# A two-layer decoder: values one unit behind the scores in the grouped attention, and the router's work in pieces in the cross attention

### What is the reference?

```python
x = x + L0_attn(layernorm(x)); x = x + L0_xattn(layernorm(x), ctx)   # causal cross attention, 16 heads of 16
x = x + L0_moe(layernorm(x))                                         # 32 experts, the best 8 of each token
x = x + L1_attn(layernorm(x)); x = x + L1_xattn(layernorm(x), ctx, ctx)   # grouped attention
x = x + L1_ffn(layernorm(x))                                         # block-quantised linear layers

# router of the experts
scores = softmax(logits := x @ wg.T); weights, idx = top_k(scores, 8); weights /= weights.sum()
# L1_attn: Xn = normalised * gamma + beta
QKV = Xn @ W_in + b_in          # so beta @ W_in can be added to b_in once
# grouped attention: 32 query heads, 8 key heads of 8
scores = einsum('bkgsd,bktd->bkgst', qh, kh) / sqrt(8)
out = einsum('bkgst,bktd->bkgsd', softmax(scores), vh)
```

### What was edited?

In the grouped attention TensorE now computes the scores of unit u + 2 first, turns unit u, and then multiplies the values of unit u - 1; VectorE's division follows one unit late as well. ScalarE and TensorE swap the parities in which queries are normalised, turned and copied, and the quantiser's pieces move to other units. In the cross attention the router's VectorE work moves behind the building of the keys, ahead of the residual add, one tile of statistics a step; only the copy of the logits out of PSUM stays ahead of the next unit, and TensorE waits for that copy and not for the choice. Beta's product with W_in moves from the last group of experts to the last cross step, and the mixer's weights are loaded two steps earlier.

```diff
...
                 sp.dma_start(route.wg[:, :], T["L0_ffn_wg"]).then_inc(route.weights, 16)
                 for n in range(2 * NP):
                     it = n // 2
-                    if n == 12:
+                    if n == 10:
                         mixer_w.load(nc, sp)
                     if n >= 2:
                         sp.wait_ge(lows, n - 1)
...
                     if WG <= t < MZ + TG:
                         pe.wait_ge(extra_in, t - WG + 1)
                     if t == LOGITS:
-                        pe.wait_ge(route.less, 1)
+                        pe.wait_ge(lg_in, 1)
                     if t == WEIGHTS:
                         pe.wait_ge(route.wt_in, 1)
+
+                def bias_of_beta(a, n):
+                    for c in range(C):
+                        i = nc.tensor.matmul(score_ps[:, a // 512, 0:n], beta[:, c, :], mixer_w.win[:, c, a:a + n], start=c == 0, stop=c == C - 1)
+                    return i
                 turn_z(0)
                 turn_z(1)
...
                     extra_taken(t - 1)
                     if t + 2 < NT:
                         turn_z(t + 2)
+                    if t == NT - 1:
+                        pe.wait_ge(mzready, TG + 1)
+                        bias_of_beta(512, 256)
                     mix_values(t)
+                    if t == NT - 1:
+                        bias_of_beta(0, 512).then_inc(biased, 1)
                     if t + 2 < NT:
                         make_k(t + 2)
                         make_vq(t + 2)
...
                     dve.wait_ge(highs, n + 1)
                     dve.scalar_tensor_tensor(low, raw, W_SCALE, high, ALU.mult, ALU.subtract).then_inc(lows, 1)
+                def beside(t):
+
+                    if 1 <= t <= TG:
+                        dve.bn_stats(route.st[:, t - 1, :], Xt[:, t - 1, :])
+                    if t == TG:
+                        dve.drain()
+                        route.gather_stats(dve)
+                    if MZ <= t < MZ + TG:
+                        j = t - MZ
+                        if j == 0:
+                            dve.wait_ge(route.rstds, 1)
+                        if j >= 2:
+                            dve.wait_ge(extras, j)
+                        route.norm_tile(dve, mz[:, t % 2, :], Xt, 0, j).then_inc(mzready, 1)
+                    if t == LOGITS + 1:
+                        route.pick(dve)
+                    if t == LOGITS + 2:
+                        route.weigh(dve, 0)
+                    if t == LOGITS + 3:
+                        route.low_z(dve, 0)
+                    if t == NT - 2:
+                        dve.wait_ge(mixer_w.here, 16 * 6)
+                        for c in range(C):
+                            i = dve.tensor_copy(beta[:, c, :], mixer_w.gb[:, 1, c:c + 1].broadcast_to([P, P]))
+                        i.then_inc(mzready, 1)
+                    if t == NT - 1:
+                        dve.wait_ge(biased, 1)
+                        for a, n in ((0, 512), (512, 256)):
+                            b = mixer_w.b_in[:, a:a + n]
+                            dve.tensor_tensor(b, b, score_ps[:, a // 512, 0:n], ALU.add)
+
                 norm_x(0)
                 norm_x(1)
                 tile_stats(dve, Xt, st, mv, range(PT, NT)).then_inc(stats, 1)
...
                 shift(0)
                 for t in range(NT):
-                    if t == LOGITS + 1:
-                        route.choose(dve, 0, turn_ps)
-                    if t == LOGITS + 2:
-                        route.weigh(dve, 0)
                     if t:
                         split_low(t - 1)
-                    if MZ <= t < MZ + TG:
-                        j = t - MZ
-                        if j == 0:
-                            dve.wait_ge(route.rstds, 1)
-                        if j >= 2:
-                            dve.wait_ge(extras, j)
-                        route.norm_tile(dve, mz[:, t % 2, :], Xt, 0, j).then_inc(mzready, 1)
-                    if t == LOGITS + 3:
-                        route.low_z(dve, 0)
+                    if t == LOGITS + 1:
+                        route.take_logits(dve, 0, turn_ps).then_inc(lg_in, 1)
                     if t + 2 < NT:
                         norm_x(t + 2)
                     if t + 1 < NT:
                         shift(t + 1)
-                    if t == TG:
-                        route.find_stats(dve, Xt, 0)
                     norm(t)
                     if t + 2 < NT:
                         build_keys(t + 2)
+                    beside(t)
                     add(t)
                 split_low(NT - 1)
...
                     pe.wait_ge(zready, count(g, 1, 0))
                     turn_tiles(nc, aux_ps[:, :, :], z, K["ident"]).then_inc(turned, 1)
-                def turn_beta():
-                    pe.wait_ge(folded, 1)
-                    pe.wait_ge(wt_in, NG)
-                    for a, n in ((0, 512), (512, 256)):
-                        for c in range(C):
-                            i = nc.tensor.matmul(aux_ps[:, a // 512, 0:n], beta[:, c, :], mixer_w.win[:, c, a:a + n], start=c == 0, stop=c == C - 1)
-                    i.then_inc(biased, 1)
...
                     if t + 2 < NT:
                         build_keys(t + 2)
                     add(t // PT, t % PT)
-                    if t == 4:
-                        qz.deviations(pool, late_stats, 5, slice(0, TG), late_rstds)
-                    if t == 8:
+                    if t in (5, 9, 13):
+                        x = (t - 5) // 4
+                        qz.deviations(pool, late_stats, 5 + x, slice(x * TG, (x + 1) * TG), late_rstds)
+                    if t == 10:
                         qz.relative(pool, 1, 0)
-                        qz.deviations(pool, late_stats, 6, slice(TG, 2 * TG), late_rstds)
-                    if t == 10:
+                    if t == 12:
                         qz.restore(pool, 1, 0).then_inc(qz.zq, 1)
-                    if t == 12:
+                    if t == 14:
                         qz.relative(pool, 2, 0)
-                        qz.deviations(pool, late_stats, 7, slice(2 * TG, 3 * TG), late_rstds)
                 pool.drain()
             @block.tensor
...
                 def steps(it, last=False):
                     for u in range(UN):
-                        turn(it, u)
-                        if u % 2 and not last:
-                            turn_z(it, u // 2 + 2)
                         if not last or u + 2 < UN:
                             score(it, u + 2)
+                        turn(it, u)
+                        if u % 2 == 0 and not last:
+                            turn_z(it, u // 2 + 2)
                         if last and u == UN - 2:
                             pe.wait_ge(qz.zq, 1)
                             qz.turn_z(nc, turn_b, K["ident_b"])
                         if last and u >= UN - 2:
                             pe.wait_ge(shifted, at(it, UN, UN + u - (UN - 2)))
                             qz.turn_weight(nc, score_b[:, u % 2, 0, :], 0, u % 2, K["ident_b"], wturned)
-                        mix_values(it, u)
+                        if it or u:
+                            mix_values(it, u - 1)
                     if last:
+                        mix_values(it, UN - 1)
                         for k in range(2):
                             qz.turn_weight(nc, score_b[:, k, 1, :], 1, k, K["ident_b"], wturned)
...
                 norm_x(1)
                 q_in(0, 0, True)
                 q_in(0, 1, True)
+                norm_x(2)
                 exponent(0, 0)
                 exponent(0, 1)
...
                 def steps(it, last=False):
                     for u in range(UN):
                         bring(it, u)
+                        t = it * PT + (u + 1) // 2 + 2
+                        if u % 2 and t < NT:
+                            norm_x(t)
                         if u % 2 == 0 and not last:
-                            norm_x(it * PT + u // 2 + 2)
-                        if u % 2 and not last:
                             q_in(it, u // 2 + 2)
-                        if not last or u + 2 < UN:
-                            exponent(it, u + 2)
-                        if it == 3 or it == 5:
-                            g = it // 2 - 1
+                        if it == 4 or it == 6:
+                            g = it // 2 - 2
                             if u == 0:
                                 act.wait_ge(late_rstds, g + 5)
                                 if g:
...
                             i = qz.norm_tile(act, Xt, g * TG + u)
                             if u == TG - 1:
                                 i.then_inc(qz.normed, 1)
+                        if not last or u + 2 < UN:
+                            exponent(it, u + 2)
                         if last and u == UN - 2:
                             act.wait_ge(qz.zTs, 1)
```

(42 more changed lines are left out.)

### What did one profiled run look like?

One profiled execution on the slowest core, in us unless ns is written; L12 is line 12 of the kernel. 1 busy time (PEld: TensorE's weight loads), 2 busy tenths in 40 slices (PEclk: granted clock), 3 DMA queues, 4 the chain that ended last, 5 costly groups with the idle time before them and its releaser, 6 DMA issues. The chain is left out here.

```text
span 1366.8 us, 24663 instructions
## 1 busy us (share of the span) xinstructions
PE 1178.5 (86%) x9328; PEld 752.8 (55%) x9336; DVE 868.6 (64%) x1668; ACT 611.2 (45%) x1122; POOL 491.3 (36%) x479
## 2 busy tenths in 40 slices
PE   4688877899997798889999999999977868788776
PEld 2455554565664576764656665656544535555444
DVE  2788873435431467655668667666666867766884
ACT  2577764435422356552332333332334545655553
POOL 4666660022122100002233333333326763342784
PEclk9799996999999689988999999999989989978997
DMA  4113000000000122415122122121200000000000
GB/s 142 35 32 72 1 2 1 1 1 1 1 1 0 36 59 71 117 50 170 57 78 68 57 72 62 63 72 63 71 14 1 1 1 2 2 2 1 4 29 31
DMA packets 53210, 52.75 MB, mean 39 GB/s; under 512 B 26778, under 2 KB 38884, under 8 KB 53092
## 3 DMA queue, kind: packets, MB, share of 16 engines
q1 hardware_dynamic: 52344, 50.90, 12.4%
q10 hardware_dynamic: 748, 0.26, 0.1%
HBM read 48.79 MB, written 2.36 MB: 37 GB/s over the span
## 5 line engine op out<-in xcount | busy, mean ns | idle before, releaser
L2004 POOL TENSOR_TENSOR moe_h_low<-moe_hid,moe_h_high 128x512 f16<-128x512 f32 x96 | 111.9, 1165 | 260.1 <-ACT moe_h_high L2109 259.7
L2109 ACT ACTIVATE moe_h_high<-moe_hid 128x512 f16<-128x512 f32 x96 | 60.4, 630 | 242.2 <-DVE moe_hid L2149 242.2
L2145 DVE SCALAR_TENSOR_TENSOR moe_tmp<-moe_slot_ps,moe_sg 128x512 f32<-128x512 f32 x96 | 66.0, 687 | 93.7 <-PE moe_slot_ps L2035 52.8
L2035 PE MATMUL moe_slot_ps<-moe_z_high,w_high 128*128 128x512 f16 x384 | 115.4, 382 | 2.7 <-DVEq L2132 2.2
L2035 PE MATMUL moe_slot_ps<-moe_z_low,w_high 128*128 128x512 f16 x384 | 115.2, 382 | 0.0
L2035 PE MATMUL moe_slot_ps<-moe_z_high,w_low 128*128 128x512 f16 x384 | 115.1, 382 | 0.0
L2044 PE MATMUL moe_out_ps<-w_high,moe_h_high 128*128 128x256 f16 x384 | 104.7, 273 | 1.0 <-POOL moe_h_low L2004 1.0
L2044 PE MATMUL moe_out_ps<-w_low,moe_h_high 128*128 128x256 f16 x384 | 104.7, 273 | 0.0
L2044 PE MATMUL moe_out_ps<-w_high,moe_h_low 128*128 128x256 f16 x384 | 104.7, 273 | 0.0
L557 POOL TENSOR_TENSOR rr<-rr,cst 128x32 f32<-128x32 f32 x16 | 87.2, 5450 | 2.6 <-issue 0.5
L2149 DVE TENSOR_TENSOR moe_hid<-moe_tmp,moe_spread 128x512 f32<-128x512 f32 x96 | 67.2, 700 | 16.5 <-issue 10.2
(11 more groups left out here) (404 smaller groups left out, 3054.5 us busy)
## 6 DMA issues: line engine op xcount, KB each, us to landing
moe_spread<-moe_routes SPq DMA_DIRECT2D x64, 192.0 KB, 2.7
moe_spread<-moe_routes SPq DMA_DIRECT2D x64, 128.0 KB, 2.9
moe_spread<-moe_routes SPq DMA_DIRECT2D x64, 64.0 KB, 2.6
x_up_raw<-in_L_ffn_w_dram SPq DMA_DIRECT2D x16, 192.0 KB, 2.7
x_up_raw<-in_L_ffn_v_dram SPq DMA_DIRECT2D x16, 192.0 KB, 3.3
x_down_raw<-in_L_ffn_w_dram SPq DMA_DIRECT2D x8, 384.0 KB, 3.3
X<-in_x_dram SPq DMA_DIRECT2D x4, 512.0 KB, 9.2
feed_raw<-in_L_attn_mem_w_dram SPq DMA_DIRECT2D x4, 512.0 KB, 6.5
```

Of the source, the lines that this page charges most:

```text
L2004: pool.tensor_tensor(h_low[:, b, :], hid[:, b, :], h_high[:, b, :], ALU.subtract).then_inc(lows, 1)
L2035: i = nc.tensor.matmul(slot_ps[:, b, x, :], ws[:, c, x, chunk_at(n)], zs[:, it % 2, c, :], start=k == 0, stop=k == 3 * C - 1)
L2109: act.activation(h_high[:, n % 2, :], hid[:, n % 2, :], ACT.Copy).then_inc(highs, 1)
L2145: dve.scalar_tensor_tensor(tmp[:, b, :], slot_ps[:, b, 1, :], H_SCALE / W_SCALE, sg[:, b, :], ALU.mult, ALU.mult).then_inc(taken, 1)
```

### How fast was the old version?

| | before |
|---|---|
| median of 3 runs | 1367.62 us (1367.23 to 1371.89) |
| profiled execution, its own time | 1368.65 us |
| its span | 1366.8 us |
| mean granted TensorE clock | 0.928 |
| busy share: TensorE, VectorE, ScalarE, GpSimd | 86%, 64%, 45%, 36% |

### Faster or slower?

Faster: a run takes 1.5% less time than it did.

The changed kernel took 1349.48 us, the median of 5 runs (1347.26 to 1354.73), against 1367.96 us (1367.23 to 1371.89): the ratio is 0.9853 with a 95% interval of 0.9828 to 0.9878. It is estimated from all runs and is not the quotient of the two medians, which is 0.9865. The profiled execution of the changed kernel took 1354.73 us, the slowest of the five, with a span of 1352.9 us and a mean granted clock of 0.927.

A forecast was written before the change was run, and what follows sets the result against it. The prediction took no engine as full in the grouped attention, bound by a ring of waits; gains of 18 (grouped), 7 (router) and 1 us (beta), less 2, gave 24 us and 1344 us, 8 in 10 between 1331 and 1357.

The forecast's parts named there:

- the ring: Grouped attention: scores, softmax, ScalarE's copy and values wait for one another in a loop, at 4.55 us a unit.
- the term: Grouped attention: 31 x 0.75, about 23 us gained, counted as 18 for filling, draining and parts at the lower clock.
- VectorE then always finds scores waiting: Grouped attention: with scores first and values one unit late, VectorE never lacks scores; its work estimated at 3.8 us a unit.
- VectorE's own work: Grouped attention: 3.03 us for a unit without a gap, estimated at 3.8 us average with statistics and quantiser's pieces.
- The cross attention, forecast at 7 us: Cross attention: router's statistics, choice and weights, put where VectorE waits before the residual add, free about 7 us.
- Beta's product, forecast at 1 us: Experts to last cross step: of 2.5 us on TensorE, about half fits into idle time, 1 us gained.
- The 2 us held back for the quantised stage: Quantised stage: 2 us may be lost because it now receives its second scale later.
- The slower outcome: Grouped attention mostly at TensorE's low clock: about 4.9 us a unit, 11 us lost, 1376 us; chance of slower 0.04.
- The sum: Whole kernel: 18 + 7 + 1 = 26 us gained, less 2 us possibly lost, 24 us, so 1343.6 us.

### Why was the prediction right in direction and too high in the grouped attention?

- **The outcome and its main cause.** 1344 us was forecast and 1349.48 measured, a ratio of 0.9853 (0.9828 to 0.9878) where 0.983 was forecast. The kernel is faster because two orders of work changed. Values one unit late take ScalarE's copy of the turned probabilities out of TensorE's way: its values waited 22.2 us for that copy before and not at all after, two grouped units fall from 8.02 us to 6.98, and the stretch of the grouped scores from 141.8 us to 132.8. The router's work, put in pieces where VectorE waited, shortens the cross attention from 155.2 us to 147.8; and by the stages beta's product, put into idle time of TensorE, shortens the experts from 385.3 us to 381.2. Alone, the change of the grouped attention gave 7.1 us (3.8 to 10.3) and that of the cross attention and the experts 10.5 us (7.1 to 13.8).
- **The grouped attention: the ring was right, the term was mis-sized, 9.0 us instead of 18.** Before, the scores, the softmax, ScalarE's copy and the values of a unit waited for one another in a ring; the prediction opened it and said that VectorE then always finds scores waiting. It did not: it waited 21.1 us for scores (34.5 before). That step failed because the sum counted VectorE and TensorE and left out GpSimd, 36% busy. Scores come first now, so they ask earlier for the block keys, while the residual add that GpSimd does ahead of building them waits for a division that comes a unit later. TensorE waited 13.9 us for keys (1.2 before). With the keys built ahead of the add, and nothing else changed, the kernel took 1326.49 us, the stretch 111.9 us and two units 6.39 us. The same edit on the kernel before gave a ratio of 0.9993 (0.9975 to 1.0012): the order on GpSimd became a limit only when the ring through ScalarE was gone. So the change opened some 30 us in this stretch, 141.8 to 111.9, and the keys' place gave 20.9 of it back. VectorE's own work was mis-sized the other way: put at 3.8 us a unit, it was 94.57 us busy over the 32 units of that run, some 3.0 us a unit. The 9.0 us is one pair of traces: in the kernel with the cross attention and the experts alone changed, the old grouped loop took 146.8 us, which makes it 14.0; either is below 18, and so is the 7.1 us (3.8 to 10.3) measured by time.
- **Why late keys cost more than the wait itself.** The waits of TensorE for keys come to 13.9 us, but 20.9 us came off the stretch when the keys were built ahead of the add. Four of them, 2.22 to 3.01 us long, stood behind a piece of the quantiser on GpSimd, and the scores behind each took 1.98 us instead of 1.09. With only these pieces moved behind the keys, the add still ahead, the kernel took 1329.5 us, 20 below the change, the stretch 117.2 us, and the granted clock from 1164 us to the last scores was 1.00, against 0.84 and less after 1168 us in the changed kernel. The short waits of about 0.52 us a pair, which the add costs, are the rest: 117.2 us against 111.9.
- **In order.** The Trainium skill, "PSUM — Partial Sum Buffer", section "Engine vs sequencer instructions", says that the queues of ScalarE, VectorE and GpSimd are strictly first in, first out. The trace agrees: GpSimd stood idle for 4.39 us ahead of the add at 1143.58, and built the next keys only behind it, at 1144.28, though the scores that free their buffer ran before 1139.25.
- **The cross attention, forecast at 7 us: right, with 7.4.** The prediction put the router's statistics, choice and weights where VectorE waited ahead of the residual add. By the starts of VectorE's reductions, the step with statistics fell from 9.75 us to 8.02, the step behind the choice's logits from 11.37 to 9.75 and the next from 11.29 to 8.01; these are 6.6 of the 7.4. The add that waited 3.99 us for TensorE waited no more.
- **Beta's product, forecast at 1 us: right in sign, too small by the stages.** The experts took 4.1 us less, and the cross attention is no longer for it: 148.0 us with the product put back into the experts, 147.8 with it in the last cross step. The prediction let about half of the product's 2.5 us cost the cross attention; it cost nothing there, since the last projection behind it ran in 1.13 us instead of 2.08, and the experts reached the high clock 2.5 us after their start instead of 5.9 without the product. The stages of four traces with the product there and four without agree, but the time of the whole kernel does not show it: with the product put back it was 1347.37 us, 2.1 below the change, and its runs, 1343.32 to 1358.33 us, scatter too much for 4 us.
- **The 2 us held back for the quantised stage:** the time behind the last scores grew by 1.7 us, of which 1.3 lie ahead of the stage's first product (13.6 to 14.9 us). That the change causes it is not shown: with the grouped attention alone changed, the same time was 111.9 us, 2.0 less than before, at a granted clock of 0.91 against 0.87 before and after.
- **The slower outcome did not come.** The prediction allowed for a grouped stage that runs mostly at TensorE's low clock. The mean granted clock of the stretch was 0.85 before and after, and 0.90 with the keys built early; but from 1168 us to the last scores it was 0.82 after the change, so the low clock took its part of the gain.
- **Where luck helped.** The sum came within 6 us although its largest term was twice the measured one: by the stages the beta term was 3 us too low where the grouped one was 9 too high.

### What carries over to other kernels?

When a ring between engines is opened, ask of every engine in the loop, idle ones too, by when its product is now wanted and what stands ahead of it in its queue; an engine at 36% can be the next limit because of its order alone. Build what the next unit needs ahead of work that waits for the last unit, and put side jobs behind it. Test such an order both in the new kernel and in the old: here the same edit was worth 23 us in one and nothing in the other.

### What did the runs show of the hardware?

- Short holes cost TensorE more than their length when its clock fell: in the changed kernel a wait of 2.34 us for keys was followed by scores of 1.98 us, and by scores of 1.98 us again 6.07 us later, before they were back at 1.09; with waits of 0.53 and 1.51 us in another order of GpSimd they stayed at 1.09, while in the kernel with the keys ahead of the add a wait of 1.70 us ahead of the values was followed by a turn of 1.97 us. The Trainium skill, "TensorE: Matmul & The Clock Gate", section "What's actually happening", gives the two levels as 1.2 and 2.4 GHz; the records of the scores, 589 ns at the shortest and 1112 at the longest, a factor of 1.89, are near the factor of two.
- Extra work can be free or better: the four wide products of beta between the last values and the last projection, 1.98 us long, were followed by a projection of 1.13 us, where it took 2.08 us without them. It was 1.13 us in all four traces with them, and 2.07 or 2.08 us in all four without.
